# Laying the FFN tiles of early batches among the attention of late batches

### Which function is being tuned?

```python
def _autocorr_forward(queries, keys, values, ...):       # 16 heads of 16
    q, k, v = queries @ Wq.T + bq, keys @ Wk.T + bk, values @ Wv.T + bv
    corr = irfft(rfft(q) * conj(rfft(k))).mean(axis=-1)
    weights, delays = top_k(corr, 6)
    w = softmax(weights)
    out = sum over the 6 delays of w * v shifted by the delay
    return out @ Wo.T + bo
def act_quant(x):
    scale = 127.0 / clip(max(abs(x), axis=-1), 1e-05)
    return clip(round(x * scale), -128, 127) / scale
def weight_quant(w):
    scale = 1.0 / clip(mean(abs(w)), 1e-05)
    return clip(round(w * scale), -1, 1) / scale
def bitlinear(x, w, b):
    return act_quant(rmsnorm(x)) @ weight_quant(w).T + b
x = x + _autocorr_forward(layernorm(x), ctx, ctx, ...)
x = x + bitlinear(gelu(bitlinear(layernorm(x), w1, b1)), w2, b2)   # hidden width 1024
```

### Which lines change?

All four queues (and SP's) after the attention's first part are written out step by step, in another order, without `keep_busy` there and without engine loops. Steps are called with t, and the fixed distances (`tile`, `COPIED`, `TURNED`, `SUMMED`, `FINISHED`) are gone. On PE, x is still transposed by `turn_x`. The core of the diff:

```diff
-        xmax = sb("xmax", [P, NA])
+        xmax = sb("xmax", [P, 2, NA])
-        hsquare = x_f[:].rearrange("p c n -> p (c n)")
+        hsquare = [x_f[:].rearrange("p c n -> p (c n)"), prod[:].rearrange("p k d -> p (k d)")]
...
 def inverse(n, c):
-                    pe.wait_ge(s["at_used"], n * 4 + (c - 3))
+                    pe.wait_ge(s["io_made"], n * 2 + (c - 1))
...
-                mm.then_inc(s["at_done"], 1)
+                mm.then_inc(s["inv_done"], 1)
 def project(n, half):
-                    pe.wait_ge(s["at_used"], n * 4 + 2)
+                    pe.wait_ge(s["io_made"], n * 2 + 2)
+                if n:
+                    pe.wait_ge(s["res_added"], n * 2 + (half - 1))
...
+            def up(t):
+                m, j = divmod(t, NA)
+                if j == 0:
+                    pe.wait_ge(s["xt_copied"], m * 2 + 2)
+                if t == 0:
+                    pe.wait_ge(s["w_quantised"], 2)
+                    pe.wait_ge(s["b1_made"], 16 * NPART)
+                    pe.wait_ge(s["g_f_copied"], 2 * NG)
+                if t == 1:
+                    pe.wait_ge(s["res_added"], 2 * NB)
+                if t > 1:
+                    pe.wait_ge(s["hid_made"], t - 1)
...
             project(0, 1)
+            turn_g(1)
             inverse(1, 0)
-            turn_g(1)
             inverse(1, 1)
...
-            keep_busy(X_BANKS, 5)
+            turn_x(0)
             project(2, 0)
+            up(0)
             project(2, 1)
...
 def gelu:
-                    act.wait_ge(s["hq_made"], t - 3)
+                    act.wait_ge(s["hround"], t - 3)
+                    act.wait_ge(s["hss_made"], t - 3)
...
-                        keep_busy(T_BANKS + 1, 9)
...
             add_residual(0, 0)
             add_residual(0, 1)
             combine_g(1)
+            row_max(0)
             inverse_out(1, 0)
             inverse_out(1, 1)
+            x_scales(0)
             copy_g_spectrum(1)
-            out_spectrum_halves(FIRST_LATE)
+            out_spectrum_half(FIRST_LATE, 0)
+            out_spectrum_half(FIRST_LATE, 1)
+            x_deq(0)
             add_residual(1, 0)
+            inverse_out(2, 0)
+            whole_x(0)
+            inverse_out(2, 1)
             add_residual(1, 1)
...
 POOL, after out_spectrum(1):
             x_rms(0)
+            aug_parts(0)
             pool.wait_ge(s["out_half_made"], 2 * NC)
             out_spectrum(3)
-            aug_parts(0)
-            add_b2(0)
             x_rms(1)
             aug_parts(1)
-            add_b2(1)
+            h_rms(0)
             x_rms(2)
             aug_parts(2)
+            h_deq(0)
+            h_rms(1)
+            h_deq(1)
+            x_rms(3)
+            add_b2(0)
+            aug_parts(3)
```

More of the change, by code:

```diff
@@ L533, in turn_h @@
[L533 to L548, removed]
-                                   start=(k == 0), stop=(k == NK - 1))
-                mm.then_inc(s["y_done"], 1)
@@ L760, in _ @@
-            with act.Fori(2, NB) as m:
-                for j in range(NA):
-                    gelu(m, j)
-                    copy_h(m, j)
-                    square(m, j)
-            for j in range(COPIED):
-                copy_h(NB, j)
+            round_x(2)
+            centre(3)
+            gelu(1)
+            gelu(2)
+            square(1)
+            gelu(3)
+            square_x(3)
+            gelu(4)
+            gelu(5)
+            round_x(3)
+            square(2)
+            copy_h(0)
@@ L1105, in _ @@
-            for n in (2, 3):
-                dve.wait_ge(s[f"b2_added{n}"], 16)
-            with dve.Fori(2, NB) as m:
-                for j in range(NA):
-                    hidden_max(m, j)
-                    finish(m, j)
-                    h_inverse(m, j)
-                    quantise_h(m, j)
-                    whole_h(m, j)
-            for j in range(FINISHED):
-                finish(NB, j)
+            add_residual(3, 0)
+            add_residual(3, 1)
+            whole_x(2)
+            x_deq(2)
@@ new lines, in _ @@
+            whole_h(0)
+            row_max(3)
+            hidden_max(1)
+            h_inverse(1)
+            hidden_max(2)
+            x_scales(3)
+            h_inverse(2)
+            hidden_max(3)
+            quantise_h(1)
+            h_inverse(3)
+            whole_h(1)
+            quantise_h(2)
+            x_deq(3)
+            quantise_h(3)
+            hidden_max(4)
+            hidden_max(5)
+            whole_x(3)
+            h_inverse(4)
+            whole_h(2)
+            whole_h(3)
@@ new lines, in _ @@
+            quantise_h(4)
+            h_inverse(5)
+            quantise_h(5)
+            hidden_max(6)
+            finish(0)
+            whole_h(4)
+            h_inverse(6)
+            quantise_h(6)
+            finish(1)
+            whole_h(5)
+            finish(2)
+            whole_h(6)
+            finish(3)
+            hidden_max(7)
+            hidden_max(8)
+            h_inverse(7)
+            finish(4)
+            h_inverse(8)
+            quantise_h(7)
+            finish(5)
@@ new lines, in _ @@
+            whole_h(7)
+            quantise_h(8)
+            whole_h(8)
+            hidden_max(9)
+            h_inverse(9)
+            quantise_h(9)
+            finish(6)
+            whole_h(9)
+            hidden_max(10)
+            finish(7)
+            h_inverse(10)
+            quantise_h(10)
+            whole_h(10)
+            hidden_max(11)
+            finish(8)
+            h_inverse(11)
+            quantise_h(11)
+            whole_h(11)
+            hidden_max(12)
+            finish(9)
@@ new lines, in _ @@
+            h_inverse(12)
+            quantise_h(12)
+            whole_h(12)
+            hidden_max(13)
+            finish(10)
+            h_inverse(13)
+            quantise_h(13)
+            whole_h(13)
+            hidden_max(14)
+            finish(11)
+            h_inverse(14)
+            quantise_h(14)
+            whole_h(14)
+            hidden_max(15)
+            finish(12)
+            h_inverse(15)
+            quantise_h(15)
+            whole_h(15)
+            finish(13)
```

461 lines of the change are left out of this document (260 added, 201 removed).

### Where does the old version spend its time?

The page is one execution under the profiler, slowest core; times in us unless marked ns, Lnnn a source line. Parts: engine busy times, 40 slices in busy tenths (PEclk is TensorE's granted clock), DMA queues, the critical chain, the costliest instruction groups (busy, mean ns, idle before and its releaser), DMA issues.

```text
span 181.9 us, 2918 instructions
## 1 busy us (share of the span) xinstructions
PE 157.6 (87%) x869; PEld 107.3 (59%) x876; DVE 131.5 (72%) x325; ACT 103.0 (57%) x206; POOL 87.5 (48%) x156
## 2 busy tenths in 40 slices
PE   7889899998999999989999895959048999999943
PEld 2535686577556957577788583724034766555632
DVE  1628299999399953577779975556471999999992
ACT  3146616367714331213371839699737999999821
POOL 6040989766430015939107995365842335454430
PEclk9999999999999999999999999999858999999999
DMA  5999998070771000000000025707070101011012
GB/s 187 324 288 390 358 336 134 13 102 0 106 107 20 4 0 2 0 0 0 5 0 0 0 35 84 115 0 115 0 115 4 59 31 58 33 54 61 29 58 86
DMA packets 14128, 15.07 MB, mean 83 GB/s; under 512 B 1186, under 2 KB 13347, under 8 KB 14116
## 3 DMA queue, kind: packets, MB, share of 16 engines
q1 hardware_dynamic: 9892, 10.73, 17.6%
q0 software_dynamic: 4224, 4.19, 15.8%
HBM read 8.61 MB, written 2.10 MB: 59 GB/s over the span
## 4 chain that ended last, share of the span: by engine, by line
PE 58%; DVE 15%; issue 10%; ACT 10%; POOL 2%; DMA 2%; DVEq 1%; ACTq 0%; POOLq 0%
PE psum L400 16%; PE psum L413 7%; PE psum L471 6%; PE psum L482 6%; DVE c_f L1064 4%; PE psum L342 3%; PE psum L343 3%; PE psum L548 3%; DVE res L1079 2%; DVE hmax L1053 2%; ACT kv_f L612 2%; PE psum L338 2%; PE psum L426 2%; DMA ctx_in<-in_ctx 2%; PE psum L528 2%
## 5 line engine op out<-in xcount | busy, mean ns | idle before, releaser
L400 PE MATMUL psum<-wkv,c_f 128*128 128x512 f32 x64 | 29.0, 598 | 0.8 <-ACT c_f L599 0.8
L1053 DVE TENSOR_REDUCE hmax<-wf 128x1 f32<-128x1025 f32 x16 | 19.5, 1216 | 7.4 <-ACT wf L723 7.4
L400 PEld LDWEIGHTS psum<-wkv,c_f 128*128 128x128 f32 x64 | 11.9, 190 | 13.7 <-issue 12.4
L618 ACT COPY kv_f<-psum 128x512 f32<-128x512 f32 x16 | 9.2, 581 | 18.2 <-PE psum L400 18.2
L528 PE MATMUL psum<-w1q,xq_t 128*128 128x512 bf16 x58 | 15.9, 387 | 3.7 <-ACT xq_t L692 2.0
L723 ACT ACTIVATE wf<-psum,xdeq 128x1024 f32<-128x1024 f32 x16 | 17.6, 1101 | 0.0
L548 PE MATMUL psum<-w2q,kv_f 128*128 128x256 bf16 x128 | 16.4, 273 | 0.6 <-ACT xq_t L692 0.6
L731 ACT ACTIVATE x_f<-wf 128x1024 f32<-128x1024 f32 x16 | 17.0, 1060 | 0.0
L471 PE MATMUL psum<-to_signal,out_f 128*128 128x256 f32 x64 | 15.0, 385 | 0.9 <-issue 0.8
L413 PE MATMUL psum<-wq,x_f 128*128 128x256 f32 x64 | 15.1, 382 | 0.8 <-ACT x_f L599 0.8
L482 PE MATMUL psum<-wo,out_t 128*128 128x256 f32 x64 | 14.8, 384 | 0.7 <-DVE out_t L941 0.7
(11 more groups left out here) (171 smaller groups left out, 357.8 us busy)
## 6 DMA issues: line engine op xcount, KB each, us to landing
ctx_in<-in_ctx SPq DMA_DIRECT2D x4, 512.0 KB, 6.0
res<-in_x SPq DMA_DIRECT2D x4, 512.0 KB, 7.0
res<-bo_all POOLq DMA_DIRECT2D x4, 512.0 KB, 5.2
res<-b_all POOLq DMA_DIRECT2D x4, 512.0 KB, 5.5
out<-res SPq DMA_DIRECT2D x16, 128.0 KB, 1.7
wf<-in_w_t SPq DMA_DIRECT2D x1, 1024.0 KB, 9.8
wf<-in_w_t SPq DMA_DIRECT2D x2, 512.0 KB, 10.7
wkv<-in_wkv_t SPq DMA_DIRECT2D x1, 512.0 KB, 7.2
```

The source lines that it names most:

```text
L400: mm = pe.matmul(bank(K_BANKS + ft), c_f[:, c, ft * P:(ft + 1) * P], wkv[:, c, :], start=(c == 0), stop=(c == NC - 1))
L1053: dve.tensor_reduce(hmax[:, j:j + 1], hid_and_least[j], AX.X, ALU.max, apply_absolute_value=True).then_inc(s["hmax_made"], 1)
```

### How long did it take before?

| | |
|---|---|
| median of 3 runs | 183.84 us (183.71 to 184.06) |
| the profiled execution | 184.06 us, its span 181.9 us |
| granted clock of PE, mean | 0.981 |
| busy: PE, DVE, ACT, POOL | 157.6, 131.5, 103.0, 87.5 us |

### What was expected?

ACT's queue was to bound the start, DVE the last tiles: 101.4 + 57.8 + 1.5 waits + 1.0 collision = 161.7; last square 160.65 + 9.7 = 170.3, taken as 169.8; plus 2.16 = 172.0, forecast 171.8 us, range 169.5 to 176.

### What happened to the run time?

Run time went down by 6.2%.

| | before | after |
|---|---|---|
| median (range), 4 executions each | 183.95 us (183.71 to 186.59) | 172.65 us (171.17 to 173.07) |
| ratio, 95% interval | | 0.9376 [0.9305, 0.9446] |
| the profiled execution, its span | 184.06, 181.9 | 172.54, 170.7 |

What follows compares the result with a forecast made beforehand.

Steps and rivals of the forecast that it cites:

- The sum: Whole kernel: 169.8 us of span plus 2.16 around it gives 172.0 us for an execution like the profiled one.
- The bound: From 98.4 us ACT's queue decides; DVE takes over for the last seven tiles, the two limits within 2 us.
- `copy_x(0)` at 101.4: Start of the first tile on ACT: copy_x(0) can start at about 101.4 us, against 111.45 before.
- The collision: At about 100 us DVE's cast whole_x(0) meets POOL's products on shared ports: 1.0 us, bounds 0 and 1.1.
- `turn_g(1)` at nothing: On PE, turn_g(1) ahead of inverse(1, 0) makes PE wait a little and gives it back: no cost.
- ACT's work of 57.8 us: ACT's work from 101.4 us to the end of square(15), laid end to end: 57.8 us, plus 1.5 of waits.
- The tail of 9.7 us: From the last square's start to the span's end: 9.7 us, as before, the last tiles' order being unchanged.
- `finish(0)` at 133 to 134, hidden by 1 us: On DVE, finish(0) is wanted at 133 to 134; the b2 DMA it needs lands at 132.8, 1 us of slack.
- Rival 1: Four interlocked queues lose part of the gain through late steps of 1 to 3 us each: 175.3 us, chance 0.2.
- DVE's idle time of 6 to 10 us: DVE from 98.4 us to the last cast: 6 to 10 us idle, 7.6 in the forecast, 17.7 before.
- The table load: On ACT between two inverse_copy: 1.28 us, hidden in a wait for PE; costs up to 1.3 if uncovered.
- The clock full all through: PE's clock stays full throughout, the longest PE gap found in the new order being under 2 us.

Runs made afterwards that it cites:

- a_turng: Changed kernel with turn_g(1) back behind inverse(1, 0) on PE, its neighbours on ACT and DVE moved too: 171.24 us, ratio 0.9285.
- a_ref: The changed kernel run again unaltered, as the reference for the runs beside it: 173.30 us, ratio 0.9367.
- a_cast_early: Changed kernel with the cast whole_x(0) on DVE directly behind x_deq(0), ahead of add_residual(1, 0): 172.41 us.
- c_both: Changed kernel with turn_g(1) back behind inverse(1, 0) and whole_x(0) directly behind x_deq(0): 170.77 us, ratio 0.9198.
- a_dve_early: Changed kernel with four unused DVE maxima, about 2 us together, added early among the x steps: 172.16 us, ratio 0.9326.

### Why was the prediction right, point by point?

**The number.** It is close partly by luck. The sum had 172.0 for an execution at full clock with an undisturbed end; the one of the four that seems to have been so took 171.17, its span 169.4 and not 169.8, and 1.8 us around the span and not 2.16. The median lies 1.5 us above that one, because two of the four had a low clock and the profiled one ended about 1 us late, and neither was in the sum. Within the profiled span, errors of both signs met: from `copy_x(0)` to the last square 56.95 us, where the sum had 57.8 + 1.5 - 1.05 = 58.25, and behind it 10.66 for 9.7. The claim that 0.2% can be told from no change was wrong as well: the interval of the ratio is 0.7% to either side.

**The bound.** Right, and tested by the four kernels with extra work: not totals but two stages, ACT pacing the first tiles and DVE the last ones.

**`copy_x(0)` at 101.4.** It came at 103.13, just outside the stated "101 to 103", and the first GELU at 107.22 for "about 106". The collision, which the sum held as its own term of 1.0, is 0.88 of the 1.73 us; 0.76 us come from the inverse's later start and 0.1 from the transposes.

**`turn_g(1)` at nothing.** This step failed, less by its order than by the clock. With `turn_g(1)` back (a_turng) the inverse of batch 2 starts at 97.33, 0.24 us earlier, and the last `finish` 0.25 earlier. The other 0.52 us of the inverse's 0.76 stay in a_turng, where the projection of batch 1 waits 0.59 us for an `inverse_out` that DVE makes behind `row_max(0)` (1.23 us). The prediction had those early x steps free too, "in a wait of DVE"; by these rows they cost about half a microsecond, though no run takes them alone. The larger price is the clock: in about a third of the executions PE's wait of 1.05 us was followed by 1.2 GHz, which cost 1.7 us in a_ref's inverse. After's order had medians of 172.65 and 173.30, the two repairs of this one place 171.24 and 171.50: 1.1 to 2.1 us, on different chips, and more than the 0.85 us by which the forecast was missed. The clock was argued for the gaps behind 98 us only.

**ACT's work of 57.8 us.** From 103.1 to 161.3 us ACT was busy 57.7 us:

```profile
103.10:161.30 58.20, 52.22 (x390) 36.21 (x396) 50.95 (x112) 57.70 (x120) 37.02 (x89) 1.00 0.33 62
```

Its waits, put at 1.5, were 0.5, which is the larger part of why the last square starts at 160.08 and not at 160.65 in spite of the late start. The reason given, another batch's step at each place where ACT waited, is what the view of waits shows.

**The collision of 1.0 us.** Right at its place (the cast took 0.7 us longer, PE waited 0.88) and too dear at the end: a_cast_early got 0.31 us back. The sum treated ACT's start as the only input; once it is earlier, ACT meets its next inputs sooner and waits. In c_both, with the earliest start (101.69), ACT's waits between `copy_x(0)` and the last square are 0.9 us, where after has 0.3, and its chain is 64.56:

```profile
ACT pm L675 <- PE psum L459: 0.6, 1, 0.6
ACT xc_and_least L684 <- DVE row_sum L995: 0.3, 1, 0.3
```

**The tail of 9.7 us.** From the last square to the last `finish` it was 6.95 us, before and after. Behind that it was 3.71 for 2.77, with a late last store (see the last heading; its cause was not tested); in other executions of this order it was 2.6, which makes 9.55.

**`finish(0)` at 133 to 134, hidden by 1 us.** It started at 134.91 with 0.15 us of idle time ahead of it. The DMA of b2 was issued at 127.14 and took 5.7 us, so it landed at about 132.8: it wasn't the one waited for. Rival 1's other candidate, `x_deq(3)`, waited 0.9 us for the root. Neither reaches the 2 us that would have made rival 1 true.

**DVE's idle time of 6 to 10 us.** 98.40 to 164.13 us holds 58.38 us of work, 7.35 idle. **The table load** ended at 101.2, `inverse_copy(2, 1)` behind it at 101.7, and ACT then waited 1.43 us for PE: hidden. **The clock full all through** is true of the profiled execution and not of all.

### What carries over to other kernels?

Split the span at the instants where the pacing engine changes, and price a reordering by the chain between them: a start made 3.85 us later passed to the end one for one, and 0.7 of the 1.0 us by which the early cast moved it did not. Which engine paced which part showed only when small useless operations were put on one engine at a time. When an order is rewritten, look at every new idle moment of PE, far from the stage meant to gain too; where PE must wait, a few dummy matmuls inside the wait cost nothing here, and all six executions with them kept the clock. Compare the spread of executions as well as the median: here the spread (1.9 and 2.4 us in after and a_ref, against 0.4 to 1.0 in the three repaired kernels) was the sign of the fault that the profiled execution didn't show. And where executions fall into groups of clock, compare group with group: a median over both can hide a difference or make one up.

### What did the runs show of the hardware?

**The clock fell by chance.** The same order, with the same wait of 1.05 us ahead of `turn_g(1)`, kept the clock at 1.00 in the profiled execution of after and fell to 0.50 in that of a_ref. One profile can't clear an order of it; the mean clock of every execution can.

**An instruction load beside the last store.** This heading says what lies together, not what causes what. The last `finish` starts 3.71 us before the end in after's profile and 3.54 in a_turng's, but 2.6 in those of the other kernels with the changed order, and 2.77 in the kernel before's. The DMA view of the last 3 us (first the queue's packets, MB and share, then the store's KB and us from issue to landing), of after and then of a_dve_early:

```profile
q8 instruction: 1, 0.02, 2.0%
...
out<-res SPq DMA_DIRECT2D x1, 128.0 KB, 2.8
```

```profile
out<-res SPq DMA_DIRECT2D x1, 128.0 KB, 1.7
```

In the two late ones a packet of 0.02 MB of the instruction queue lies beside the last store, which lands 2.8 and 2.6 us after its issue; in ten others (the kernel before's, and all of the changed order) there is none and it lands in 1.7. That the one causes the other was not tested. The later landing goes with 1 us of a single execution: a_turng's six fall at 171.1 to 171.4 and 172.1.

**ACT's durations stretch while its rate stays.** In after a GELU is shown as 1.10 us at 143 and as 1.20 at 158.6, and reading the accumulator as 0.19 and 0.29:

```profile
143.03 1.10 ACT L716 ACTIVATE wf<-psum,xdeq 128x1024 f32<-128x1024 f32 x1
...
158.58 1.20 ACT L716 ACTIVATE wf<-psum,xdeq 128x1024 f32<-128x1024 f32 x1
```

From one GELU's start to the next, with one copy and one square between, it stays 2.51 us. Rates are therefore safer taken from starts than from durations, as the prediction's sum did.
